# Attention score tiles with a bias or a mask issued in pairs of heads

## What was changed

Where a tile has additions, the tiles of heads `j` and `j + 1` (`j` even) are issued together: main product of the one, main product of the other, and then the additions of both in turn. The semaphores that release them are raised after the last addition of each. Tiles without additions are issued as before. The plan keeps the two tiles of a pair side by side in the ring, in one step and in one half, and the small product for the row maxima stands one ring tile later in the second layer. The unchanged arithmetic of each tile is the same matmuls.

```diff
--- before.py
+++ after.py
@@ -100,7 +100,7 @@
 
 
 LAG = (1, 2)
-COMBINE_AFTER, MAX_AFTER = 1, (8, 5)
+COMBINE_AFTER, MAX_AFTER = 1, (8, 6)
 GATE_HALF, COMB_HALF = 4, 7
 PROJECT = 5
 
@@ -128,6 +128,14 @@
     return stream + [(name, K) for name, K, k in late], ends
 
 
+def first_of_pair(what):
+    return what[0] == "S" and what[2] % 2 == 0
+
+
+def second_of_pair(what):
+    return what[0] == "S" and what[2] % 2 == 1
+
+
 def two_halves(layer, H):
     return layer == 0 or H % 2 == 1
 
@@ -140,6 +148,7 @@
 
     stream, ends = s_stream(layer)
     marks = [min(stands_before(layer, H, ends), len(stream)) if H + 1 < HALVES else len(stream) for H in range(HALVES)]
+    marks = [n + first_of_pair(stream[n - 1]) for n in marks]
     plan = []
     for H in range(HALVES):
         part = stream[marks[H]:marks[H + 1] if H + 1 < HALVES else len(stream)]
@@ -147,7 +156,7 @@
         t_total, total = sum(512 - off for _, off in steps), sum(cost(x) for x in part)
         here, done, i, t_done = [[] for _ in steps], 0, 0, 512 - steps[0][1]
         for what in part:
-            while i < len(steps) - 1 and done * t_total >= total * t_done:
+            while i < len(steps) - 1 and done * t_total >= total * t_done and not second_of_pair(what):
                 i += 1
                 t_done += 512 - steps[i][1]
             here[i].append(what)
@@ -1408,30 +1417,31 @@
             def attention(l):
                 A = att[l]
 
-                def mask(out_, row, weights, moving):
-
-                    for n, (w_, m_) in enumerate(zip(weights, moving)):
-                        ins = mm(out_, w_[row:row + 64, :], m_[row:row + 64, :], start=False, stop=n == 1)
-                    return ins
-
-                def s_unit(U, what):
+                def s_adds(what, dst):
 
                     _, H, j, q, kh, w = what
                     G, pr, row = H // 2, j // 2, 64 * (j % 2)
-                    dst = bank(U % RING, 0, w)
-                    biased = l == 0 and q < 2 and kh == 1
-                    masked = l == 1 and q // 4 == kh
-                    ins = mm(dst, Qs[G][row:row + ROWS, pr, q * P:(q + 1) * P], Ks[G][row:row + ROWS, pr, 512 * kh:512 * kh + w],
-                             stop=not (biased or masked))
-                    if biased:
+                    if l == 0 and q < 2 and kh == 1:
                         h0 = 256 if q == 0 else 384
-                        for part in range(PARTS):
-                            ins = mm(bank(U % RING, h0, 512), flip[:, :], Hst[:, G % 2, j, part, 0:512 - h0], start=False, stop=part == PARTS - 1)
-                    if masked:
-                        order = (identb, identb_sw) if row == 0 else (identb_sw, identb)
-                        masks = (mask_kq, mask_kq_sw) if row == 0 else (mask_kq_sw, mask_kq)
-                        ins = mask(bank(U % RING, w - P, w), row, masks, order)
-                    ins.then_inc(A["ring_full"], 1)
+                        return [(dst[:, h0:512], flip[:, :], Hst[:, G % 2, j, part, 0:512 - h0]) for part in range(PARTS)]
+                    if l == 1 and q // 4 == kh:
+                        return [(dst[:, w - P:w], m_[row:row + 64, :], o_[row:row + 64, :])
+                                for m_, o_ in zip(*((mask_kq, mask_kq_sw), (identb, identb_sw)) if row == 0 else
+                                                  ((mask_kq_sw, mask_kq), (identb_sw, identb)))]
+                    return []
+
+                def s_main(what, dst, alone):
+                    _, H, j, q, kh, w = what
+                    G, pr, row = H // 2, j // 2, 64 * (j % 2)
+                    return mm(dst, Qs[G][row:row + ROWS, pr, q * P:(q + 1) * P], Ks[G][row:row + ROWS, pr, 512 * kh:512 * kh + w], stop=alone)
+
+                def add_in_turn(adds, done):
+
+                    for n in range(len(adds[0])):
+                        for dst, weights, moving in (adds[0][n], adds[1][n]):
+                            ins = mm(dst, weights, moving, start=False, stop=n == len(adds[0]) - 1)
+                            if n == len(adds[0]) - 1:
+                                ins.then_inc(done, 1)
 
                 def ring_unit(what):
 
@@ -1449,41 +1459,67 @@
                     else:
                         pe.wait_ge(comb_ready, 2)
 
+                    if what[0] == "S":
+                        dst = bank(U % RING, 0, what[5])
+                        adds = s_adds(what, dst)
+                        if not adds:
+                            if U >= RING:
+                                pe.wait_ge(A["ring_free"], U - RING + 1)
+                            s_main(what, dst, True).then_inc(A["ring_full"], 1)
+                        elif first_of_pair(what):
+                            other = what[:2] + (what[2] + 1,) + what[3:]
+                            assert place[l][other] == U + 1
+                            dst2 = bank((U + 1) % RING, 0, what[5])
+                            if U >= RING:
+                                pe.wait_ge(A["ring_free"], U - RING + 1)
+                            s_main(what, dst, False)
+                            if U + 1 >= RING:
+                                pe.wait_ge(A["ring_free"], U - RING + 2)
+                            s_main(other, dst2, False)
+                            add_in_turn((adds, s_adds(other, dst2)), A["ring_full"])
+                        return
                     if U >= RING:
                         pe.wait_ge(A["ring_free"], U - RING + 1)
-                    if what[0] == "S":
-                        s_unit(U, what)
-                    elif what[0] == "M":
+                    if what[0] == "M":
                         mm(bank(U % RING, 0, P)[0:48, :], mparts[:, what[1] % 2, :], identb[:, :]).then_inc(A["ring_full"], 1)
                     else:
                         nc.tensor.transpose(bank(U % RING, 0, P), gate_bufs(1)[4][:, :, :].rearrange("p e t -> p (e t)"),
                                             ident[:, :]).then_inc(A["ring_full"], 1)
 
-                def st_step(H, i, j):
+                def st_adds(H, i, j, dst):
+
                     kt, off = t_steps(l, H)[i]
                     G, h, pr, row = H // 2, H % 2, j // 2, 64 * (j % 2)
+                    wide = range(1 if kt == KT - 2 else 2) if l == 0 and h == 0 and kt >= KT - 2 else ()
+                    if wide:
+                        return [(dst[:, q * P:(q + 1) * P], Hst[:, G % 2, j, part, P * (len(wide) - 1 - q):P * (len(wide) - q)], flip[:, :])
+                                for q in wide for part in range(PARTS)]
+                    if l == 1 and kt * P == 512 * h + off:
+                        return [(dst[:, 0:P], o_[row:row + 64, :], m_[row:row + 64, :])
+                                for o_, m_ in zip(*((identb, identb_sw), (mask_kq, mask_kq_sw)) if row == 0 else
+                                                  ((identb_sw, identb), (mask_kq_sw, mask_kq)))]
+                    return []
+
+                def st_main(H, i, j, alone):
+                    kt, off = t_steps(l, H)[i]
+                    G, pr, row = H // 2, j // 2, 64 * (j % 2)
                     m = HG * (steps_before(l, H) + i) + j
-
                     if m >= 3:
                         pe.wait_ge(A["e_done"], m - 2)
-                    w = 512 - off
-                    q0 = 512 * h + off
-                    b_ = 4 + m % 3
-                    extra = []
-                    if l == 0 and h == 0 and kt == KT - 2:
-                        extra = [(0, Hst[:, G % 2, j, part, 0:P]) for part in range(PARTS)]
-                    if l == 0 and h == 0 and kt == KT - 1:
-                        extra = [(q * P, Hst[:, G % 2, j, part, P * (1 - q):P * (2 - q)]) for q in range(2) for part in range(PARTS)]
-                    masked = l == 1 and kt * P == q0
-                    ins = mm(bank(b_, 0, w), Ks[G][row:row + TROWS, pr, kt * P:(kt + 1) * P],
-                             Qs[G][row:row + TROWS, pr, q0:q0 + w], stop=not (extra or masked))
-                    for n, (c0, lhsT) in enumerate(extra):
-                        ins = mm(bank(b_, c0, c0 + P), lhsT, flip[:, :], start=False, stop=n == len(extra) - 1)
-                    if masked:
-                        order = (identb, identb_sw) if row == 0 else (identb_sw, identb)
-                        masks = (mask_kq, mask_kq_sw) if row == 0 else (mask_kq_sw, mask_kq)
-                        ins = mask(bank(b_, 0, P), row, order, masks)
-                    ins.then_inc(A["st_ps"], 1)
+                    q0 = 512 * (H % 2) + off
+                    return mm(bank(4 + m % 3, 0, 512 - off), Ks[G][row:row + TROWS, pr, kt * P:(kt + 1) * P],
+                              Qs[G][row:row + TROWS, pr, q0:q0 + 512 - off], stop=alone)
+
+                def st_step(H, i, j):
+
+                    m = HG * (steps_before(l, H) + i) + j
+                    adds = st_adds(H, i, j, bank(4 + m % 3))
+                    if not adds:
```

(5 more changed lines are left out.)

## The program it belongs to

```python
# layer 0
energy = jnp.einsum('bhqd,bhkd->bhqk', q, k)
rel = jnp.clip(pos[:, None] - pos[None, :] + (N - 1), 0, bias_table.shape[0] - 1)
energy = energy + bias_table[rel].transpose(2, 0, 1)[None]
att = softmax(energy / (scaling * temp))
out = jnp.einsum('bhqk,bhkd->bhqd', att, v)
# layer 1
attn = jnp.einsum('bhqd,bhkd->bhqk', Q, K) * scale
attn = jnp.where(causal, attn, -jnp.inf)
y = jnp.einsum('bhqk,bhkd->bhqd', softmax(attn), V)
```

## Where the time went without the edit

| | us |
|---|---|
| kernel, median of 3 (lowest, highest) | 1358.47 (1350.97, 1362.86) |
| the profiled execution | 1350.26 |
| its span | 1348.2 |
| TensorE matmul busy | 1148.4 (85%) |
| VectorE busy | 920.8 (68%) |
| ScalarE busy | 696.1 (52%) |
| GpSimd busy | 201.1 (15%) |

### Profiler output for the unedited kernel

How to read it: one execution, slowest core, us unless ns; L and a number is a source line. 1 busy time by engine, 2 the same in 40 slices (tenths; PEclk the granted TensorE clock), 3 DMA queues, 4 the chain that set the end, 5 groups by cost and what they waited for, 6 DMA issues and landing times.

```text
span 1348.2 us, 19063 instructions
## 1 busy us (share of the span) xinstructions
PE 1148.4 (85%) x6931; PEld 551.6 (41%) x6931; DVE 920.8 (68%) x1669; ACT 696.1 (52%) x1326; POOL 201.1 (15%) x310
## 2 busy tenths in 40 slices
PE   6499999999899999998884876899997987888387
PEld 4366666422222322322142433344442754654165
DVE  6677877788698899885056854787871544654567
ACT  4344444337587778777524144566777221230466
POOL 2145555000011010100000000112311000000200
PEclk9799999769899999999586566899999988887688
DMA  4611232022111101100007231110222300000060
GB/s 136 216 54 51 78 109 74 23 73 58 36 39 33 33 18 34 41 10 18 9 9 213 72 77 39 53 39 28 82 82 88 102 0 0 0 1 0 0 252 31
DMA packets 60998, 77.93 MB, mean 58 GB/s; under 512 B 15617, under 2 KB 39793, under 8 KB 57841
## 3 DMA queue, kind: packets, MB, share of 16 engines
q1 hardware_dynamic: 60912, 76.81, 18.4%
HBM read 61.58 MB, written 14.56 MB: 56 GB/s over the span
## 4 chain that ended last, share of the span: by engine, by line
PE 62%; DVE 18%; ACT 7%; DMA 5%; issue 4%; SPq 3%; DVEq 0%; POOL 0%; ACTq 0%
PE PS L1352 60%; DVE mx L1128 4%; ACT arena L814 3%; DVE g_hi_lo L1225 3%; DMA sums<-arena 2%; SPq L466 2%; ACT g_hi_lo L865 1%; DMA arena<-k_dram 1%; DVE w_hi_lo L1328 1%; DVE arena L1337 1%; PE PS L1365 1%; DVE fw L1238 1%; PE PS L1642 1%; SPq L484 1%; DVE arena L1309 1%
## 5 line engine op out<-in xcount | busy, mean ns | idle before, releaser
L1352 PE MATMUL PS<-arena 128*32 128x512 f32 (+13 forms) x3680 | 646.9, 499 | 64.2 <-DVE mx L1128 33.1
L1128 DVE TENSOR_REDUCE mx<-PS 128x1 f32<-128x512 f32 (+3 forms) x896 | 506.6, 624 | 102.6 <-PE PS L1352 98.7
L814 ACT ACTIVATE arena<-PS 128x512 f32<-128x512 f32 (+3 forms) x896 | 439.0, 556 | 266.4 <-PE PS L1352 263.0
L1352 PEld LDWEIGHTS PS<-arena 128*32 128x32 f32 (+3 forms) x3680 | 167.4, 107 | 447.8 <-DVE mx L1128 176.0
L1225 DVE TENSOR_TENSOR g_hi_lo<-fw,g_hi_lo 128x512 fp32r<-128x512 f32 x80 | 91.7, 1147 | 47.8 <-ACT g_hi_lo L865 47.7
L1352 PE MATMUL PS<-x_hi,w_hi_lo 128*128 128x512 f32 x320 | 113.8, 398 | 0.8 <-DVE fw L1238 0.4
L750 POOL TENSOR_TENSOR fw<-fw,arena 128x512 f32<-128x512 f32 x64 | 90.7, 1422 | 100.9 <-DVE fw L1238 100.9
L873 ACT ACTIVATE fw<-PS 128x512 f32<-128x512 f32 x80 | 47.9, 599 | 97.6 <-PE PS L1352 97.6
L1352 PE MATMUL PS<-g_hi_lo,w_hi_lo 128*128 128x512 f32 x240 | 75.5, 423 | 15.8 <-DVE g_hi_lo L1225 15.8
L703 POOL TENSOR_TENSOR arena<-arena,fw 128x512 f32<-128x512 f32 x32 | 41.0, 1281 | 273.5 <-DMA fw<-sum_dram 273.5
L1352 PE MATMUL PS<-e_hi_lo,w_hi_lo 128*128 128x512 f32 x192 | 62.8, 409 | 9.1 <-DVE e_hi_lo L1282 9.1
(11 more groups left out here) (239 smaller groups left out, 1199.1 us busy)
## 6 DMA issues: line engine op xcount, KB each, us to landing
arena<-comb_dram SPq DMA_DIRECT2D x24, 1024.0 KB, 5.2
fw<-sum_dram SPq DMA_DIRECT2D x32, 256.0 KB
arena<-k_dram SPq DMA_DIRECT2D x16, 408.0 KB
q_dram<-arena SPq DMA_DIRECT2D x24, 256.0 KB, 3.9
k_dram<-arena SPq DMA_DIRECT2D x24, 256.0 KB, 3.7
arena<-q_dram SPq DMA_DIRECT2D x16, 384.0 KB
arena<-drev_dram SPq DMA_DIRECT2D x32, 192.0 KB, 3.5
fw<-in_ffn_w SPq DMA_DIRECT2D x10, 384.0 KB, 5.0
```

The source lines that it names most:

```text
L814: s.activation(Pr[:, m % 8, 0:w], bank(4 + m % 3, 0, w), ACT.Exp).then_inc(A["e_done"], 1)
L1128: v.reduce_max(mx[:, H % 2, kh, n:n + 1], bank(U % RING, 0, w), axis=AX.X, negate=True).then_inc(A["ring_free"], 1)
L1352: return nc.tensor.matmul(out_, lhsT, rhs, start=start, stop=stop)
```

## A guess before measuring

The prediction took TensorE as tightest only in part, with VectorE holding a first-layer step of four heads to at least 2.5 us. It summed 1358.5 - 9 (first layer) - 2 (second) = 1347.5 us, range 1334 to 1362 us.

## On the chip

The edit cost 0.9% of the run time.

| | before | after |
|---|---|---|
| kernel, median (lowest, highest), us | 1356.57 (1348.9, 1362.86) | 1366.91 (1362.05, 1371.57) |
| executions | 8 | 8 |
| the profiled execution, us | 1350.26 | 1364.53 |
| its span, us | 1348.2 | 1362.6 |
| mean granted clock of it | 0.879 | 0.874 |

The ratio is 1.009, 95% interval 1.0059 to 1.0121: the kernel became slower by 10.3 us, where 11 us faster was forecast. All ratios with an interval leave out executions over 1.5% above the fastest of the same kernel, so they need not equal the ratio of the medians, which are over all executions.

The account below looks back on a forecast made before the run.

Parts of the forecast that it names:

- First step: First layer, biased steps: one head's row tile already runs beside the next's column tile, so pairing removes no streaming, 0 us.
- Second step: First layer, 64 biased pairs: each saves one change between half-array products and full-array additions, about 0.2 us, 12.8 us together.
- Third step: First layer: VectorE's bound and later release of a pair's first tile reduce the 12.8 us gain to 9 us.
- Fourth step: Second layer, 256 masked pairs: both row halves already stream together, so only 2 us gained, mostly where same-half tiles met.
- The opposing case: All 320 pairs: release waits for second bank, uncovered 0.1 us each, 1390 us, or 1369 us at half; over 1% slower 0.15.

## Review

### Why the prediction was wrong

**The cause.** The kernel became slower by 10.3 us because the tiles for the exponential are issued in pairs. With these tiles put back to one by one, and the ring tiles still in pairs, it took 1356.29 us in the median (the kernel before in the same series 1358.36 us; ratio 1.0026, interval 0.9985 to 1.0067); with only these tiles in pairs it took 1373.93 us (ratio 1.0131, interval 1.0053 to 1.0208). Read at one mean granted clock, 0.875, these are 1359.8 and 1370.7 us, against 1356.9 us before and 1366.9 us with the whole change. In the trace a half of the first layer whose exponential tiles have bias takes 24.54 us instead of 23.47 us, and a half of the second with only masked ones 9.16 us instead of 8.32 us.

**First step, "products are already overlapped, so pairing takes away no streaming": right, and half of the story.** What it left out is that pairing takes the old overlap away before it makes its own. Before, the product of an exponential tile ran beside that of a ring tile of the other head. With two exponential tiles side by side ahead of the ring tiles, and no overlap between them, the biased half took 24.93 us, against 23.71 us with those tiles single: 1.22 us lost by the place alone. TensorE's busy time in the half rose with it, from 22.62 to 23.59 us: 0.97 us of products that no longer ran beside each other. Both products first, with the additions still tile by tile, gave 0.77 us back (24.16 us). The additions in turn took 0.38 us again (24.54 us). Against single tiles that is 0.83 us lost, and TensorE was busy for only 0.25 us of it.

**Second step, "one change between half-array and full-array work is saved per pair, about 0.2 us, 64 times, 12.8 us": this failed.** It priced TensorE's work and not the ring of waits that TensorE stands in. The saving itself was also smaller: twelve additions together took 0.77 us (500.21 to 500.98) where two groups of six had taken 2 x 0.44 us (497.40 to 497.84 in the timeline before), 0.11 us saved a pair. ScalarE starts on the first tile of a pair when the additions of both are done; the second tile of the next pair needs the bank of that very exponential, since there are three banks. Exponential, product and twelve additions then follow each other: pairs came every 1.80 us at ScalarE, and every 1.85 us at TensorE, where two single tiles had taken 1.52 us. With the first tile released after its own additions it was 1.51 us at ScalarE. For the biased ring tiles the saving is real in the half where they lie, 22.36 to 21.84 us for four pairs (0.13 us each), eight times 0.5 = 4 us where 6.4 us were counted, but part comes back in the other half (23.45 to 23.71 us with only ring tiles in pairs), so that they net 8 x 0.24 = 1.9 us in the first layer.

**Third step, "VectorE's bound and the later release take some back, 9 us remain": the sign was wrong.** The later release, with the additions in turn, cost 0.38 us in each of eight halves, 3 us, by itself. VectorE's 0.62 us a tile did not change, but its ring tiles come behind both tiles of a pair: in the two steps with bias it idled 1.23 and 1.56 us where it had idled 0.52 and 1.07 us, and then got six tiles at once, for which TensorE in turn waited. With the exponential tiles single and the ring tiles in pairs the two idle times were 0.52 and 1.07 us again. The 1.2 us of difference is enough for the 0.83 us that the half lost, so by the trace the loss passes through VectorE's late start. TensorE's product with the values, which now stands behind the fourth exponential tile and not the third, puts the ring tiles back too; no run tells how much of the loss is its.

**Fourth step, "the second layer gives 2 us": wrong.** Two halves at full clock take 30.12 us instead of 29.25 us, 0.87 us more. Of it 0.44 us is there with the changed plan and no pair at all, 0.18 us with ring pairs added, 0.25 us with exponential pairs added (0.72 us lost in the half with only masked tiles, 0.47 us given back in the other). The second product of a pair waited 0.31 us for ScalarE's bank. Why the plan costs 0.44 us there stays open.

**The sum.** Taking the parts one after the other and eight times two halves of each layer: plan +3.1 us, ring pairs -0.5 us, exponential pairs +8.6 us, together 11.3 us, against 10.3 us measured. The order of adding matters: put on the plan first, exponential pairs cost 15.0 us and ring pairs then give 6.8 us back. The plan's 3.1 us is only seen in the trace; the kernel with the plan alone was not slower (ratio 1.0012, interval 0.9967 to 1.0057).

**The opposing case** of the prediction, a pair released only when its second tile's bank is free while the queue stands and ring tiles wait, was part of what happened: the waits for the bank and VectorE's idle time are in the trace. It did not name the larger first loss, the old overlap given up. Its price (32 us at 0.1 us a pair on 320 pairs, 16 us with savings) was too high. Its chance of 15% was for slower by over 1%; the measured 0.9% lies just inside the 45% for "within 1%", but outside the stated range of 1334 to 1362 us.

The Trainium skill, "TensorEngine Tiling (Array Packing)", section "Gotcha 1: PSUM Pressure", says that row tiling raises PSUM pressure, because different row tiles have to write to different banks. By that rule a pair holds two of the three banks at once; this trace agrees, with TensorE's second product waiting 0.16 us and 0.31 us for ScalarE. The Trainium skill's "TensorE: Matmul & The Clock Gate", section "The mechanism" of its Part 3, says that matmuls start and end strictly in the order of issue. By that rule no ring tile can pass a product that waits; the trace agrees in that VectorE stood idle for 1.56 us while its tiles were behind it.

**The clock.** In the profiled execution the last two halves of attention took 35.85 us instead of 24.75 us, mostly because the granted clock was 0.50 to 0.58 there and had been 0.99 to 1.00. That looks like the whole loss, and it isn't. With those two halves in single tiles the clock still fell, later (the last half 22.75 us), and at equal mean clock the kernel stayed at 1366.6 us against 1366.9 us with the whole change. Executions of the kernel before differ from each other by as much with the clock (1338.96 to 1364.88 us). Over all executions the mean clock was 0.877 before and 0.874 after, a difference worth about 2 us by the 8.3 us for 0.01 below. Whether pairs in the halves ahead of it make the fall more likely stays open: it was seen in the traces of the four kernels that have exponential pairs with the additions in turn or without overlap, and not in the other four (one of which has exponential pairs, both products first and the additions tile by tile), one trace each.

### What to carry to other kernels

Before tiles are regrouped for overlap in TensorE's array, look in the timeline for what each product already overlaps with; a new grouping first gives that up. Then follow the loop that the group joins: with n banks, a group of two that is released together lets its reader start later and asks for a bank that the reader has not freed, and that part of its price is read from the reader's start-to-start time, not from TensorE's columns. If tiles are paired all the same, release the first after its own additions: that alone took the pair from 1.80 to 1.51 us at ScalarE in the step with six additions, and the half from 24.54 to 24.16 us.

### What I had not expected of the hardware

Two kernels whose total times differ by 1% can differ by 11 us in one stretch, mostly through the granted clock, and be level elsewhere for the same reason: 24.75 against 35.85 us in the last two halves, 233.8 against 233.5 us in the thirteen halves ahead of them. Over 25 executions of one kernel, mean clocks differed and 0.01 of clock went with 8.3 us. A stretch that repeats (halves equal to 0.02 us) at full clock tells such changes apart far below that spread.
